# Latent attention: turned probability tiles moved inside SBUF in four transfers each, in place of a write to DRAM and a read

## The chip, the cores and the metric

One core of one Trainium2 chip. Times are device microseconds of one execution of the whole program; the number that counts is the median over the runs shown. A profiled execution is one more run, with the hardware profiler on.

## What is computed

The program runs a chain of four blocks over 2048 tokens of width 128, all in float32: a state space block, a local transformer of two layers, a latent attention and a mixture of experts. The change touches the third. Cut to what matters, it is:

```
c_q, c_kv = h @ w_down_q.T, h @ w_down_kv.T            # (1, 2048, 64) each
q, k, v = per head of 16: c @ w_up.T                   # heads of 64
scores = einsum('bhqd,bhkd->bhqk', rope(q), rope(k)) / sqrt(64)
attn = softmax(scores)                                 # over all 2048 keys
out = einsum('bhqk,bhkd->bhqd', attn, v)
out = out @ w_out.T + residual
```

For each of 16 heads there is a 2048 x 2048 matrix of probabilities. For the product with v the keys have to lie on the partitions, while the scores come out with the queries there, so each tile of probabilities has to be turned.

## The kernel before, in words

`latent_attention` (L1360 on) has two blocks of engine programs behind a normalising stage. The first (L1472) makes the lowered tensor `c`, the values, and the keys and queries of the first pair of heads. The second (L1819) is the latent loop. It has 64 units (`UNITS`, 16 heads by 4 chunks of 512 queries); a unit U has four tiles r = 0 to 3 of 128 queries, so tile G = 4U + r. All engines run the same nest: a hardware loop of four passes over i, unrolled inside over two `turn`s, four j and two w; w is U's parity. Between passes each engine jumps back to the start of its body.

For tile G the work goes like this.

- PE: `score_pair` (L1630) makes the scores of tile G + 1 for 2048 keys in two halves, each when ACT has read that half of the score banks; `turn_tiles` (L1650) turns 4 of the 16 key blocks of tile G by matmul (the "near" ones); then a quarter of a `mix` (L1684), values times turned probabilities.
- DVE: `row_max` (L1662) over each half of the scores of G + 1; then `turn_blocks` (L1769) turns the other 12 key blocks of tile G (the "far" ones) in squares of 32 x 32, into `blocks[:, r]`.
- ACT: `exps` (L1675), then `copy_tiles` (L1657) of the near part.
- SP: carries the far part to its place. The 32 x 32 turn leaves key 32j + a of query group i on partition 32i + a. `write_blocks` (L1779) writes `blocks[:, r]`, 128 partitions of 6144 bytes, to a DRAM tensor `bounce`; `read_blocks` (L1784) reads it back in another order, 128 partitions of four runs of 1536 bytes, into `far[:, w, 4r:4r+4]`, where partition 4a + j holds key block row (a, j).

The buffers set the order. `blocks` has one place for each r: DVE's `turn_blocks` waits at L1772 until the write of the same r, one unit earlier, has landed (`written[r]`). `far` has two places, by w. The mixes of unit U (tiles r = 0 to 2 take two to eight of the key pairs, L1817) read what unit U - 2 left in `far[:, w]`; with the last of them PE raises `mix_done`, and only then may SP refill that place. So the tiles of U are mixed two units on. SP's program per unit (L1825 to L1841) is an order written out by hand: wait for the reads of the unit two back, write tile 0, read tile 3 of the unit before; wait for an output and load the next 64 KB mixer (`load_mixer`, L1431); write tile 1; wait for `mix_done`; read tile 0; then write 2, read 1, write 3, read 2. A read waits for its own write to land (L1785). PE waits for `landed[w]` ahead of a unit's first mix (L1912), and ahead of an `output` (L1715) for up to four semaphores (L1918 to L1921).

Ahead of the loop `load_front` (L1444, running beside the normalising stage) fills `far` and half of `bounce` with zeros from `near`, eleven transfers of 768 KB, so that the first mixes and reads find something; SP waits for them at L1486 to L1489. Behind the loop PE finishes the last two units (L1936 to L1954): a `mix_far` over the first 12 sixteenths of `far[:, 1]` waits for tiles 0 to 2, one over the last four for tile 3 (`tail_landed`).

Of the kernel before, what the change touches and what calls it, by code (L numbers as in the profile page):

```python
# [6 lines left out]
F32 = mybir.dt.float32  # L7
# [5 lines left out]
P = 128  # L13
# [1333 lines left out]
PAIRS_G = HEADS_G // 2  # L1347
QW = 4 * P
UNITS = HEADS_G * NC
RT = 4  # L1350
# [6 lines left out]
RUN = FAR * 32  # L1357


def latent_attention(nc, dram, const, x, acc):  # L1360
# [6 lines left out]
    with Space(nc, "g") as sp:  # L1367
        c = sp.sb("c", [P, S])
        waves = sp.sb("waves", [P, HALVES, 2, QH])
        blocks = sp.sb("blocks", [P, RT, 4, FAR, 32])  # L1370
# [6 lines left out]
        near = sp.sb("near", [P, 2, NEAR, QW])  # L1377
        far = sp.sb("far", [P, 2, RT * 4, FAR, 32])
# [10 lines left out]
        mixed = sp.sb("mixed", [P, QW])  # L1389
        scaled = sp.sb("scaled", [P, 2, RT * D])  # L1390
        exchanged = sp.sb("exchanged", [P, 2, CH])
        bounce = nc.dram_tensor("bounce", (2 * RT, P * 4 * RUN), F32).ap()
        score = sp.ps("score", [P, 4, CH])
        mix_ps = sp.ps("mix_ps", [P, CH])
        turned = sp.ps("turned", [P, CH])
# [1 line left out]
        m = {n: sp.sem("m_" + n) for n in  # L1397
             ("w_loaded0", "w_loaded1", "first_full", "first_free", "k_first", "q_first", "score_done", "maxes",
              "front_loaded", "waves_loaded", "sides_set", "first_turned", "hT_ready", "down_done", "c_ready", "doubled",
              "v_done", "v_copied", "m_done", "m_copied", "q_placed", "k_placed", "rows_set",  # L1400
              "exp_done", "turn_done", "near_copied", "blocks_turned", "written0", "written1", "written2", "written3", "landed0",
              "landed1", "mix_done", "mixed_ready", "out_full", "out_taken", "added", "piece_full", "piece_taken",
              "parts_ready", "order", "near_read", "zeroed", "values_set", "rescaled", "halves_added", "floor_ready",
              "gap_ready", "fall_ready", "weighted_ready", "total_ready", "inverse_ready", "combined", "mixer_loaded0",
              "mixer_loaded1", "mixers_stored", "tail_landed", "exchanged")}
        mixer_loaded = [m["mixer_loaded0"], m["mixer_loaded1"]]
        w_loaded = [m["w_loaded0"], m["w_loaded1"]]
        written = [m["written0"], m["written1"], m["written2"], m["written3"]]
        landed = [m["landed0"], m["landed1"]]
        def projected(out, turn, kind, swap, cols):  # L1410

            rows = (slice(64, P), slice(0, 64))[kind]
# [31 lines left out]
        def load_front(sync):  # L1444
            for d, n in ((norm, "g_norm"), (w_down, "w_down")):
                sync.dma_start(d, dram[n]).then_inc(m["front_loaded"], 16)
            load_w(sync, 0, 0)
            load_w(sync, 1, 1)
            sync.dma_start(waves[:], dram["g_waves"]).then_inc(m["waves_loaded"], 16)
            for d, n in ((w_v, "w_v"), (w_o, "w_o")):  # L1450
                sync.dma_start(d, dram[n]).then_inc(m["sides_set"], 16)
            clear_retired(sync)
            sync.wait_ge(m["zeroed"], 1)
            for w in range(2):
                for r in range(RT - w):
                    sync.dma_start(far[:, w, 4 * r:4 * r + 4], near[:].rearrange("p a t n -> p (a t n)")
                                   [:, 0:4 * RUN]).then_inc(landed[w], 16)
            for r in range(RT):
                sync.dma_start(bounce[4 + r].rearrange("(p x) -> p x", p=P), near[:].rearrange("p a t n -> p (a t n)")
                               [:, 0:4 * RUN]).then_inc(written[r], 16)  # L1460

        def set_front(pool):
            nc.gpsimd.memset(near[:], 0.0).then_inc(m["zeroed"], 1)
# [8 lines left out]
        with nc.Block() as block:  # L1472
            down_ps = (turned, mix_ps)

            @block.sync
            def _(sync):
                sync.wait_ge(m["m_copied"], 4)
                sync.dma_start(stored_mixers.rearrange("h p n -> p h n"), mixers).then_inc(m["mixers_stored"], 16)
                sync.wait_ge(m["mixers_stored"], 16)
                load_mixer(sync, 0, 1)  # L1480
                sync.wait_ge(m["v_copied"], 4)
                for k in range(4):
                    sync.dma_start(values[k:P:4, NEAR:].rearrange("p t c -> p (t c)"), spread_values[32 * k:32 * k + 32])\
                        .then_inc(m["values_set"], 16)
                sync.wait_ge(m["values_set"], 64)
                for w in range(2):  # L1486
                    sync.wait_ge(landed[w], 64 - 16 * w)
                for r in range(RT):
                    sync.wait_ge(written[r], 16)  # L1489
                sync.wait_ge(w_loaded[1], 16)  # L1490
                sync.wait_ge(mixer_loaded[0], 16)

# [276 lines left out]
        def turn_blocks(dve, r, G):  # L1769

            dve.wait_ge(m["exp_done"], 2 * G + 2)
            dve.wait_ge(written[r], 4 * (G - r) + 16)  # L1772
            for half in range(2):
                at = half * 2 * CH + TURN * P
                ins = nc.vector.transpose(blocks[:, r, :, REST * half:REST * (half + 1)].rearrange("p j t c -> p t j c"),  # L1775
                                          probs[:, r % 2, at:at + REST * P].rearrange("p (t j a) -> p t j a", j=4, a=32))
            ins.then_inc(m["blocks_turned"], 1)

        def write_blocks(sync, w, r, G):  # L1779
            sync.wait_ge(m["blocks_turned"], G + 3)  # L1780
            sync.dma_start(bounce[4 * w + r].rearrange("(p x) -> p x", p=P),
                           blocks[:, r].rearrange("p j t c -> p (j t c)")).then_inc(written[r], 16)

        def read_blocks(sync, w, r, G, signal=None):  # L1784
            sync.wait_ge(written[r], 4 * (G - r) + 32)  # L1785
            sync.dma_start(far[:, w, 4 * r:4 * r + 4].rearrange("p i t c -> p i (t c)"),
                           bounce[4 * w + r].rearrange("(i p x) -> p i x", i=4, p=P)).then_inc(signal or landed[w], 16)

        def exchange(act, n, k):
            act.wait_ge(m["piece_taken"], n + 1)  # L1790
# [28 lines left out]
        with nc.Block() as block:  # L1819

            @block.sync
            def _(sync):
                with sync.Fori(0, PAIRS_G // 2) as i:
                    for turn in range(2):
                        g = 2 * i + turn  # L1825
                        for j in range(NC):
                            for w in range(2):
                                U = 8 * g + 2 * j + w
                                G, H = 4 * U, 8 * g + 2 * j
                                sync.wait_ge(landed[w], 64 * (4 * g + j + 1))  # L1830
                                write_blocks(sync, w, 0, G)
                                read_blocks(sync, 1 - w, 3, G - 1)
                                sync.wait_ge(m["out_full"], H + 1 + w)
                                load_mixer(sync, 1 - w, 2 * (2 * i + turn + (j + 3) // NC) + w)
                                write_blocks(sync, w, 1, G + 1)
                                sync.wait_ge(m["mix_done"], U + 1)
                                read_blocks(sync, w, 0, G)
                                if j == 0 and w == 0:
                                    sync.wait_ge(m["piece_full"], 4 * g + 1)
                                    load_w(sync, turn, g + 2)  # L1840
                                write_blocks(sync, w, 2, G + 2)  # L1841
                                read_blocks(sync, w, 1, G + 1)
                                write_blocks(sync, w, 3, G + 3)
                                read_blocks(sync, w, 2, G + 2)
                read_blocks(sync, 1, 3, 4 * UNITS - 1, m["tail_landed"])
                sync.wait_ge(m["tail_landed"], 16)
                for w in range(2):
                    sync.wait_ge(mixer_loaded[w], 16 * (UNITS // 2 + 1 - w))
                    sync.wait_ge(w_loaded[w], 16 * (PAIRS_G // 2 + 1))
# [34 lines left out]
            def _(pe):  # L1884
# [5 lines left out]
                with pe.Fori(0, PAIRS_G // 2) as i:  # L1890
                    for turn in range(2):
                        g = 2 * i + turn
                        for j in range(NC):
                            for w in range(2):
                                U = 8 * g + 2 * j + w
                                for r in range(RT):
# [12 lines left out]
                                    pe.wait_ge(m["near_copied"], G + 1)  # L1909
                                    turn_tiles(pe, r)  # L1910
                                    if r == 0:
                                        pe.wait_ge(landed[w], 64 * (4 * g + j + 1))  # L1912
                                    if r == 3:
                                        pe.wait_ge(m["mixed_ready"], U + 2)
                                        pe.wait_ge(m["near_copied"], 4 * U + 1)
# [22 lines left out]
                pe.wait_ge(m["mixed_ready"], UNITS + 1)  # L1938
                pe.wait_ge(mixer_loaded[0], 16 * (UNITS // 2 + 1))
                output(pe, mixer_now[0])  # L1940
                pe.wait_ge(landed[0], 64 * (4 * PAIRS_G + 1))
                mix(pe, 0, range(2, 8))
                pe.wait_ge(m["mixed_ready"], UNITS + 2)
                pe.wait_ge(m["out_taken"], UNITS + 2)
                output(pe, mixer_now[1])
                pe.wait_ge(m["near_copied"], 4 * UNITS + 1)
                mix(pe, 1, range(0, TURN))
                pe.wait_ge(landed[1], 64 * (4 * PAIRS_G + 1) - 16)
                mix_far(pe, 1, slice(0, 12), False)
                pe.wait_ge(m["tail_landed"], 16)  # L1950
                mix_far(pe, 1, slice(12, 16), True).then_inc(m["mix_done"], 1)
                pe.wait_ge(m["mixed_ready"], UNITS + 3)
                pe.wait_ge(m["out_taken"], UNITS + 3)
# [578 lines left out]
```

## Time and profile before

| what | us |
|---|---|
| median of 3 runs | 1995.36 |
| lowest and highest of them | 1994.33, 1996.09 |
| the profiled execution, its own time | 2000.96 |
| its span in the profile | 1999.0 |
| PE busy in the span | 1845.0 |
| DVE busy | 1583.9 |
| ACT busy | 1390.2 |
| POOL busy | 1028.8 |

Over the span 454.04 MB were moved by DMA: 230.86 MB were read from HBM and 206.83 MB written. An engine's busy time is the time that its instructions took; PE counts matmuls, whose ends are modelled, and PEld its weight loads, which run beside them. SPq stands for SP's issuing of DMA transfers. An idle time is put down to what released the instruction behind it; "issue" means that nothing the profile shows did. The DMA share is the mean busy share of the core's 16 DMA engines; it can come out a little above 1 in a short window.

### The profile page before, as it was taken

The page shows a single profiled execution, that of the slowest core. Times are in us where ns is not written, and L with a number is a line of the kernel's source. Part 1 is how long each engine was busy: PE and PEld are TensorE (multiplying, and loading weights), DVE is VectorE, ACT ScalarE, POOL GpSimd, SP SyncE. Part 2 cuts the span into 40 slices and gives each one's busy share as a digit, 9 for nine tenths or more (in the row PEclk, how much of TensorE's full clock was granted, in tenths as well). Part 3 has the DMA queues.
Part 4 walks back from the last instruction along what each step waited for, and adds up shares of the span by engine and source line. Part 5 has one row for each costly group of instructions (what it writes and reads, how often), then busy time and mean ns, then how long its engine had stood idle before and what let it go on. Part 6 is the DMA issues. An engine that isn't in the chain of part 4 may idle for free. (4 is left out here: it accounts for less than half of the span.)

```text
span 1999.0 us, 34934 instructions
## 1 busy us (share of the span) xinstructions
PE 1845.0 (92%) x11066; PEld 897.4 (45%) x11066; DVE 1583.9 (79%) x2378; ACT 1390.2 (70%) x2776; POOL 1028.8 (51%) x1027
## 2 busy tenths in 40 slices
PE   5767998889868999999999998999999999999798
PEld 2553585558543334333343343333433433433456
DVE  6788865786556888888889887888988888888455
ACT  6555784478436887887887886788787778878221
POOL 0637742674216566556646645655654664665100
PEclk9898899999978999999999999999999999999799
DMA  1100302030064999998999998999999899999253
GB/s 39 67 1 6 83 3 75 6 79 6 14 248 159 332 344 336 341 348 300 345 340 332 334 340 307 329 330 348 336 337 330 311 344 335 342 348 331 88 124 69
DMA packets 201589, 454.04 MB, mean 227 GB/s; under 512 B 12064, under 2 KB 159264, under 8 KB 200256
## 3 DMA queue, kind: packets, MB, share of 16 engines
q1 hardware_dynamic: 201408, 451.76, 65.0%
q8 instruction: 97, 1.59, 0.3%
q14 instruction: 84, 0.69, 0.1%
HBM read 230.86 MB, written 206.83 MB: 219 GB/s over the span
## 5 line engine op out<-in xcount | busy, mean ns | idle before, releaser
L1665 DVE TENSOR_REDUCE g.lowest<-g_score 128x1 f32<-128x1024 f32 x514 | 606.0, 1220 | 164.6 <-PE g_score L1635 164.6
L1679 ACT ACTIVATE g.probs<-g_score,g.lowest 128x1024 f32<-128x1024 f32 x514 | 567.9, 1109 | 209.3 <-DVE g.lowest L1665 207.6
L1635 PE MATMUL g_score<-g.keys,g.queries 64*128 64x512 f32 x2056 | 508.2, 613 | 20.9 <-issue 12.2
L1775 DVE STREAM_TRANSPOSE g.blocks<-g.probs 128x768 f32<-128x768 f32 x512 | 467.1, 951 | 0.9
L1695 PE MATMUL g_mix_ps<-g.far,mid.y_tok 128*64 128x512 f32 x1560 | 378.3, 606 | 0.0
L1635 PEld LDWEIGHTS g_score<-g.keys,g.queries 64*128 64x128 f32 x2056 | 182.1, 188 | 290.2 <-ACT g.probs L1679 164.7
L1735 POOL TENSOR_TENSOR g.scaled<-g.scaled,g.coef 128x1024 f32<-128x1024 f32 x66 | 125.1, 1896 | 257.2 <-ACT g.scaled L1727 257.2
L1655 PEld LDWEIGHTS g_turned<-top.ident,g.probs 128*128 128x128 f32 x1024 | 107.8, 141 | 196.3 <-issue 195.5
L1655 PE MATMUL g_turned<-top.ident,g.probs 128*128 128x128 f32 x1024 | 168.9, 288 | 0.0
L1424 POOL TENSOR_TENSOR g.queries<-mid.y_tok,g.exchanged 64x512 f32<-64x512 f32 x128 | 162.2, 1267 | 9.8
L1695 PEld LDWEIGHTS g_mix_ps<-g.far,mid.y_tok 128*64 128x64 f32 x1560 | 95.0, 136 | 146.0 <-issue 145.9
L1659 ACT ACTIVATE g.near<-g_turned 128x512 f32<-128x512 f32 x256 | 151.9, 593 | 0.0
L1791 ACT ACTIVATE g.exchanged<-mid.y_tok 32x1024 f32<-32x1024 f32 x129 | 136.0, 1054 | 14.2 <-issue 11.1
L1695 PE MATMUL g_mix_ps<-g.near,mid.y_tok 128*64 128x512 f32 x528 | 128.5, 608 | 0.0
L1766 POOL TENSOR_TENSOR g.coef<-g.fall,g.inverse 128x8 f32<-128x8 f32 x65 | 13.1, 202 | 198.9 <-DVE g.inverse L1762 193.2
L1679 ACT ACTIVATION_READ_ACCUMULATOR g.probs<-g_score,g.lowest 128x1 f32 x514 | 100.7, 196 | 0.0
L1738 POOL TENSOR_TENSOR g.scaled<-g.scaled 128x512 f32<-128x512 f32 x66 | 84.3, 1277 | 5.2
L1741 POOL TENSOR_TENSOR top.x_tok<-top.x_tok,g.scaled 128x512 f32<-128x512 f32 x66 | 83.7, 1268 | 5.2
L1419 POOL TENSOR_TENSOR g.keys<-mid.y_tok,g.exchanged 64x512 f32<-64x512 f32 x64 | 81.4, 1272 | 5.0
L1799 POOL TENSOR_TENSOR mid.y_tok<-mid.y_tok,g.waves 128x512 f32<-128x512 f32 x64 | 80.1, 1272 | 0.4
L1799 POOL TENSOR_TENSOR g.exchanged<-g.exchanged,g.waves 128x512 f32<-128x512 f32 x64 | 80.0, 1270 | 0.0
L1727 ACT ACTIVATE g.scaled<-g_side 128x1024 f32<-128x1024 f32 x67 | 68.8, 1026 | 14.6 <-PE g_side L1719 14.6
(373 smaller groups left out, 2845.2 us busy)
## 6 DMA issues: line engine op xcount, KB each, us to landing
g.far<-bounce SPq DMA_DIRECT2D x257, 768.0 KB, 7.1
bounce<-g.blocks SPq DMA_DIRECT2D x256, 768.0 KB, 7.1
e.share<-shares SPq DMA_DIRECT2D x8, 1024.0 KB, 17.7
g.far<-g.near SPq DMA_DIRECT2D x7, 768.0 KB, 13.3
lt.early<-turns SPq DMA_DIRECT2D x2, 2048.0 KB, 9.4
lt.early<-la0.v SPq DMA_DIRECT2D x6, 512.0 KB, 9.4
lt.early<-la1.v SPq DMA_DIRECT2D x6, 512.0 KB, 10.0
bounce<-g.near SPq DMA_DIRECT2D x4, 768.0 KB, 18.4
```

The costliest lines, as they stand in the source:

```text
L1424: return engine.tensor_tensor(queries[half * 64:half * 64 + 64, turn, head, at * width:(at + 1) * width], first[head * 64:head * 64 + 64], ...
L1635: nc.tensor.matmul(score[:, 2 * pair + odd], queries[rows, turn, head, cols], keys[rows, turn, head, pair * CH:(pair + 1) * CH], start=Tru ...
L1655: ins = nc.tensor.transpose(turned[:, to:to + P], probs[:, r % 2, at:at + P], ident[:])
L1659: nc.scalar.activation(near[:, w, :, r * P:(r + 1) * P], turned[:].rearrange("p (t n) -> p t n", n=P), ACT.Copy)\
L1665: nc.vector.tensor_reduce(lowest[:, unit, half, r:r + 1], score[:, 2 * half:2 * half + 2].rearrange("p b n -> p (b n)"), AX.X, ALU.max, ne ...
L1679: nc.scalar.activation(probs[:, r % 2, half * 2 * CH:(half + 1) * 2 * CH], score[:, 2 * half:2 * half + 2].rearrange("p b n -> p (b n)"), ...
L1695: ins = nc.tensor.matmul(out, values[:, at], moving, start=(k == 0), stop=(k == T // 2 - 1))
L1735: nc.gpsimd.tensor_tensor(parts, parts, coef[:, unit].unsqueeze(3).broadcast_to([P, 2, RT, D]), ALU.mult)\
L1738: nc.gpsimd.tensor_tensor(scaled[:, 0], scaled[:, 0], scaled[:, 1], ALU.add).then_inc(m["halves_added"], 1)
L1775: ins = nc.vector.transpose(blocks[:, r, :, REST * half:REST * (half + 1)].rearrange("p j t c -> p t j c"), probs[:, r % 2, at:at + REST * ...
L1791: nc.scalar.activation(exchanged[32 * k:32 * k + 32], raw[32 * (k ^ 1):32 * (k ^ 1) + 32], ACT.Copy)\
L1799: nc.gpsimd.tensor_tensor(part, part, waves[:, 2 * at:2 * at + 2, swap], ALU.mult)\
```

## The change

A turned tile now goes from `blocks` straight to `far`. For each of the four query groups i there is one transfer: 32 source partitions (32i to 32i + 31) with 6144 bytes each, to all 128 partitions of `far[:, w, 4r + i]` with 1536 bytes each. `bounce` and its semaphores are gone. `sent[r]` counts the four transfers of a tile (4 x 16); DVE waits for it before it turns into `blocks[:, r]` again, and PE before it mixes. Since the transfer writes `far` directly, all of a unit's sends but that of the tile before wait for `mix_done`. The counters start at 80 (`PRIMED`), with the zero fills and an increment by SP.

```diff
-        bounce = nc.dram_tensor("bounce", (2 * RT, P * 4 * RUN), F32).ap()
...
             sync.wait_ge(m["zeroed"], 1)
-            for w in range(2):
-                for r in range(RT - w):
-                    sync.dma_start(far[:, w, 4 * r:4 * r + 4], near[:].rearrange("p a t n -> p (a t n)")
-                                   [:, 0:4 * RUN]).then_inc(landed[w], 16)
+            zeros = near[:].rearrange("p a t n -> p (a t n)")[:, 0:4 * RUN]
             for r in range(RT):
-                sync.dma_start(bounce[4 + r].rearrange("(p x) -> p x", p=P), near[:].rearrange("p a t n -> p (a t n)")
-                               [:, 0:4 * RUN]).then_inc(written[r], 16)
+                sync.dma_start(far[:, 0, 4 * r:4 * r + 4], zeros).then_inc(m["far_zeroed"], 16)
+            for r in range(RT - 1):
+                sync.dma_start(far[:, 1, 4 * r:4 * r + 4], zeros).then_inc(sent[r], 16)
+            sync.dma_start(blocks[:, RT - 1], zeros).then_inc(sent[RT - 1], 16)
...
-                for w in range(2):
-                    sync.wait_ge(landed[w], 64 - 16 * w)
+                sync.wait_ge(m["far_zeroed"], 64)
                 for r in range(RT):
-                    sync.wait_ge(written[r], 16)
+                    sync.wait_ge(sent[r], 16)
+                for r in range(RT - 1):
+                    sync.sem_inc(sent[r], PRIMED - 16)
...
             dve.wait_ge(m["exp_done"], 2 * G + 2)
-            dve.wait_ge(written[r], 4 * (G - r) + 16)
+            dve.wait_ge(sent[r], 16 * (G - r) + PRIMED)
...
-        def write_blocks(sync, w, r, G):
-            sync.wait_ge(m["blocks_turned"], G + 3)
-            sync.dma_start(bounce[4 * w + r].rearrange("(p x) -> p x", p=P),
-                           blocks[:, r].rearrange("p j t c -> p (j t c)")).then_inc(written[r], 16)
-
-        def read_blocks(sync, w, r, G, signal=None):
-            sync.wait_ge(written[r], 4 * (G - r) + 32)
-            sync.dma_start(far[:, w, 4 * r:4 * r + 4].rearrange("p i t c -> p i (t c)"),
-                           bounce[4 * w + r].rearrange("(i p x) -> p i x", i=4, p=P)).then_inc(signal or landed[w], 16)
+        def send_blocks(sync, w, r):
+            for i in range(4):
+                sync.dma_start(far[:, w, 4 * r + i], blocks[32 * i:32 * i + 32, r]).then_inc(sent[r], 16)
...
                                 G, H = 4 * U, 8 * g + 2 * j
-                                sync.wait_ge(landed[w], 64 * (4 * g + j + 1))
-                                write_blocks(sync, w, 0, G)
-                                read_blocks(sync, 1 - w, 3, G - 1)
+                                sync.wait_ge(m["blocks_turned"], G + 2)
+                                send_blocks(sync, 1 - w, 3)
                                 sync.wait_ge(m["out_full"], H + 1 + w)
                                 load_mixer(sync, 1 - w, 2 * (2 * i + turn + (j + 3) // NC) + w)
-                                write_blocks(sync, w, 1, G + 1)
                                 sync.wait_ge(m["mix_done"], U + 1)
-                                read_blocks(sync, w, 0, G)
+                                send_blocks(sync, w, 0)
                                 if j == 0 and w == 0:
                                     sync.wait_ge(m["piece_full"], 4 * g + 1)
                                     load_w(sync, turn, g + 2)
-                                write_blocks(sync, w, 2, G + 2)
-                                read_blocks(sync, w, 1, G + 1)
-                                write_blocks(sync, w, 3, G + 3)
-                                read_blocks(sync, w, 2, G + 2)
-                read_blocks(sync, 1, 3, 4 * UNITS - 1, m["tail_landed"])
-                sync.wait_ge(m["tail_landed"], 16)
+                                sync.wait_ge(m["blocks_turned"], G + 4)
+                                send_blocks(sync, w, 1)
+                                sync.wait_ge(m["blocks_turned"], G + 5)
+                                send_blocks(sync, w, 2)
+                sync.wait_ge(m["blocks_turned"], 4 * UNITS + 2)
+                send_blocks(sync, 1, 3)
+                for r in range(RT):
+                    sync.wait_ge(sent[r], 64 * UNITS + PRIMED)
...
                                     if r == 0:
-                                        pe.wait_ge(landed[w], 64 * (4 * g + j + 1))
+                                        for k in range(RT):
+                                            pe.wait_ge(sent[k], 64 * U + PRIMED - 64)
...
-                pe.wait_ge(landed[0], 64 * (4 * PAIRS_G + 1))
+                for k in range(RT):
+                    pe.wait_ge(sent[k], 64 * (UNITS - 1) + PRIMED)
                 mix(pe, 0, range(2, 8))
...
-                pe.wait_ge(landed[1], 64 * (4 * PAIRS_G + 1) - 16)
+                for k in range(RT - 1):
+                    pe.wait_ge(sent[k], 64 * UNITS + PRIMED)
                 mix_far(pe, 1, slice(0, 12), False)
-                pe.wait_ge(m["tail_landed"], 16)
+                pe.wait_ge(sent[RT - 1], 64 * UNITS + PRIMED)
```

## Rows read from the trace of the kernel before

**Rows 1.** The page, the span in 40 slices of 50 us, busy tenths.
```profile
PE   5767998889868999999999998999999999999798
...
DMA  1100302030064999998999998999999899999253
```

**Rows 2.** Windows: us; busy of PE, PEld, DVE, ACT, POOL; PEclk, DMA share, GB/s.
```profile
720.00:820.00 100.00, 100.00 (x532) 40.05 (x530) 87.83 (x96) 82.17 (x136) 56.47 (x61) 1.00 0.97 342
...
1220.00:1320.00 100.00, 94.64 (x482) 37.47 (x479) 80.72 (x88) 75.91 (x125) 48.73 (x55) 0.97 0.89 315
```

**Rows 3.** Groups by line, PE, 620 to 1846 us: busy, mean ns, idle before.
```profile
L1635 PE MATMUL g_score<-g.keys,g.queries 64*128 64x512 f32 x2048 | 504.4, 611 | 12.6 <-issue 12.2 <-ACT g.probs L1679 0.4
L1695 PE MATMUL g_mix_ps<-g.far,mid.y_tok 128*64 128x512 f32 x1536 | 373.0, 606 | 0.0
```

**Rows 4.** The page, costliest groups, DVE's transposes: busy, mean ns, idle before.
```profile
L1775 DVE STREAM_TRANSPOSE g.blocks<-g.probs 128x768 f32<-128x768 f32 x512 | 467.1, 951 | 0.9
```

**Rows 5.** Waits of SP's DMA queue: us in total, times, longest us.
```profile
SPq L1786 <- DMA bounce<-g.blocks: 374.8, 179, 5.1
```

**Rows 6.** Windows as in rows 2, three stretches of transfers: 64 rows, 128 rows, 32 rows.
```profile
232.00:236.00 4.00, 4.00 (x30) 2.86 (x28) 0.99 (x3) 3.64 (x15) 1.04 (x1) 0.50 1.04 238
236.00:240.00 4.00, 3.60 (x33) 2.26 (x36) 2.43 (x7) 3.04 (x15) 1.71 (x2) 0.50 0.98 211
...
582.00:586.00 4.00, 2.74 (x24) 2.44 (x28) 0.12 (x2) 1.54 (x2) 0.00 (x0) 0.50 1.02 427
...
606.00:607.00 1.00, 0.00 (x0) 0.00 (x0) 1.00 (x3) 0.00 (x0) 0.93 (x2) 1.00 0.55 138
```

**Rows 7.** Timeline, SP's issues of moves inside SBUF: start us, us.
```profile
228.23 0.60 SPq L773 DMA_DIRECT2D lt.early<-la0.v  x1
...
604.91 2.43 SPq L1483 DMA_DIRECT2D mid.y_tok<-mid.y_tok  x4
```

**Rows 8.** Timeline, PE, two mixes of a unit and an output: start us, us.
```profile
1005.80 1.94 PE L1695 MATMUL g_mix_ps<-g.far,mid.y_tok 128*64 128x512 f32 x8
1007.67 1.16 PE L1719 MATMUL g_side<-top.upto,g.mixed 64*128 64x128 f32 x16
...
1015.44 1.94 PE L1695 MATMUL g_mix_ps<-g.far,mid.y_tok 128*64 128x512 f32 x8
```

**Rows 9.** Timeline, DVE's transposes in the unit behind: tiles 0, 1 and 3.
```profile
1025.23 1.81 DVE L1775 STREAM_TRANSPOSE g.blocks<-g.probs 128x768 f32<-128x768 f32 x2
...
1030.42 1.83 DVE L1775 STREAM_TRANSPOSE g.blocks<-g.probs 128x768 f32<-128x768 f32 x2
...
1040.11 1.81 DVE L1775 STREAM_TRANSPOSE g.blocks<-g.probs 128x768 f32<-128x768 f32 x2
```

**Rows 10.** Timeline, SP, the read behind the mix in rows 8.
```profile
1017.50 0.37 SPq L1786 DMA_DIRECT2D g.far<-bounce  x1
```

**Rows 11.** DMA issues: count, KB each, median us from issue to landing.
```profile
mid.y_tok<-mid.y_tok SPq DMA_DIRECT2D x4, 96.0 KB, 2.4
```

**Rows 12.** Instructions that write lt.early, SP: duration ns min/median/max, first and last start.
```profile
L773 SPq DMA_DIRECT2D lt.early<-la0.v x5: 572/1356/1788, 227.0 to 237.5; - x5
```

**Rows 13.** Timeline, PE's first scores behind the front block.
```profile
614.16 3.79 PE L1635 MATMUL g_score<-g.keys,g.queries 64*128 64x512 f32 x8 [8.30 <-PEq L1472]
```

**Rows 14.** Timeline, SP and PE behind the loop.
```profile
1841.51 0.37 SPq L1786 DMA_DIRECT2D g.far<-bounce  x1
...
1848.35 5.53 SPq L1786 DMA_DIRECT2D g.far<-bounce  x2
...
1855.71 5.35 PE L1707 MATMUL g_mix_ps<-g.far,mid.y_tok 128*64 128x384 f32 x48
```

**Rows 15.** Timeline, PE, the first scores behind each of the three back-edges.
```profile
926.37 3.68 PE L1635 MATMUL g_score<-g.keys,g.queries 64*128 64x512 f32 x8 [3.16 <-issue]
...
1234.45 3.79 PE L1635 MATMUL g_score<-g.keys,g.queries 64*128 64x512 f32 x8 [5.37 <-issue]
...
1542.06 3.78 PE L1635 MATMUL g_score<-g.keys,g.queries 64*128 64x512 f32 x8 [3.71 <-issue]
```

More of the change, by code:

```diff
@@ L1400, in latent_attention @@
               "v_done", "v_copied", "m_done", "m_copied", "q_placed", "k_placed", "rows_set",
-              "exp_done", "turn_done", "near_copied", "blocks_turned", "written0", "written1", "written2", "written3", "landed0",
-              "landed1", "mix_done", "mixed_ready", "out_full", "out_taken", "added", "piece_full", "piece_taken",
+              "exp_done", "turn_done", "near_copied", "blocks_turned", "sent0", "sent1", "sent2", "sent3", "far_zeroed",
+              "mix_done", "mixed_ready", "out_full", "out_taken", "added", "piece_full", "piece_taken",
               "parts_ready", "order", "near_read", "zeroed", "values_set", "rescaled", "halves_added", "floor_ready",
               "gap_ready", "fall_ready", "weighted_ready", "total_ready", "inverse_ready", "combined", "mixer_loaded0",
-              "mixer_loaded1", "mixers_stored", "tail_landed", "exchanged")}
+              "mixer_loaded1", "mixers_stored", "exchanged")}
         mixer_loaded = [m["mixer_loaded0"], m["mixer_loaded1"]]
         w_loaded = [m["w_loaded0"], m["w_loaded1"]]
-        written = [m["written0"], m["written1"], m["written2"], m["written3"]]
-        landed = [m["landed0"], m["landed1"]]
+        sent = [m["sent0"], m["sent1"], m["sent2"], m["sent3"]]
+        PRIMED = 80
         def projected(out, turn, kind, swap, cols):
```

## The prediction

> **What bounds the kernel now.** I began with the slices of the span: from slice 13 to 37 of 40, about 620 to 1846 us, the latent loop, PE and DMA both stand at nine tenths or more [rows 1]. Two resources look full, so the next question is which one the other waits for. In windows of 100 us PE is busy all the time, at full clock; only the three windows that hold a back-edge of the hardware loop are lower, the lowest at 94.64 [rows 2]. Grouped by line over the loop, PE's scores sit idle 12.6 us in all, 12.2 of it put down to "issue", and the mixes that read the moved tiles 0.0 [rows 3]. DVE's transposes, which wait until a tile's buffer is free, sit idle 0.9 us over 512 of them [rows 4]. The one long wait for the bounce is SP's own, a read behind its write: 374.8 us [rows 5]. So the bounce is busy, but no compute engine waits for it. PE is the bound; DMA runs in its shade. A cheaper transfer has nothing to give in steady state. It can take away, if it outgrows its cover.
>
> **The bytes.** A tile is 768 KB, 786 thousand bytes, written once and read once. The new kernel moves it once, without DRAM. This halves the bytes; as none of them is on the path, it is worth 0 in the loop. The cover is PE's work on one unit of four tiles: 1226 us over 64 units, 19.1 us each.
>
> **The rate of the new transfer.** No row shows 32 source rows going to 128. Transfers from 128 SBUF rows, the zero fills, ran at 427 GB/s at a DMA share of 1.02 [rows 6]: 1.9 us a tile. Moves from 64 rows to 64 in the first layer ran at 238 and 211 GB/s with the engines just as busy [rows 6]: 225 GB/s, 3.5 us a tile. So half the rows had half the rate. If it halves again with 32 rows, 112 GB/s, a tile takes 7.0 us. The nearest row by its source is that of four moves of 32 rows to 32, at 606 us: 138 GB/s, but with the engines busy 0.55 of the time [rows 6], so 250 GB/s while they worked; SP fed them no faster, taking 2.43 us to issue four of 96 KB [rows 7]. That row speaks against a second halving, so I take 225 GB/s, 3.5 us a tile, and keep 1.9 and 7.0 as the ends.
>
> The Trainium skill, "SBUF — State Buffer", section "Door 1: The DMA port swizzle", says that 32 neighbouring partitions reach only 8 of the 16 DMA ports, the same as 64 do. It is a rule against this change, as every transfer then reads through half of the ports; by its figures, an estimate, a tile takes 786 KB / 218 GB/s = 3.6 us in place of 1.8, a unit 14.4 us, which the cover still holds, so that the sum would be 0; by the halving that the rows alone would suggest it would not be. The rows agree with the rule as far as 64 partitions (225 against 427 GB/s).
>
> **Does the cover hold?** Per unit: 4 x 3.5 = 14.0 us, and 0.3 for the mixer's 64 KB at that rate: 14.3 of 19.1 us. Above (19.1 - 0.3) / 4 = 4.7 us a tile (167 GB/s) it breaks. The order changes too: a tile no longer leaves its buffer as soon as it is turned, but only when the far buffer's mix is over, so tiles 0, 1 and 2 leave in a bunch. In the unit shown that mix ends on PE at 1017.38 (1015.44 + 1.94), and SP's next issue stands at 1017.50 [rows 8, 10]. DVE turns into the same buffers again at 1025.23 (tile 0), 1030.42 (tile 1) and, for tile 3, 1040.11: 7.7, 12.9 and 22.6 us later [rows 9]. A 96 KB move landed 2.4 us after its issue [rows 11]; less 0.4 for its bytes, 2.0 us is fixed. So the four tiles land 5.5, 9.0, 12.5 and 16.0 us after 1017.50, each ahead of DVE; the tightest is tile 0, by 2.2 us. Queued behind DVE's wait are the row maxima of the tile after next, and ACT's exp and PE's scores wait for those. PE's own need comes later: a unit's tiles are mixed two units on, a whole unit and more after that issue.
>
> **SP.** It goes from 8 tile transfers in a unit to 16. A move inside SBUF took 0.60 us to issue in a queue with room [rows 7], a bounce read 0.37 [rows 10]. With the mixer's load, 17 x 0.6 = 10.2 of 19.1 us. From above: such issues had a median of 1.36 us in a queue full of 512 KB pieces [rows 12]. I take 0.6, as the four small ones took that as well; a full queue only means that DMA sets the pace. Behind SP's new wait for the mix stand only sends and the load of w, which is wanted most of a pair later; the mixer's load goes ahead of it.
>
> **PE's waits.** One semaphore becomes four ahead of a unit's first mix. The output at 1007.67 also waits for four, and starts 1.87 us after a mix of 1.94 us [rows 8]: PE's sequencer takes met waits while matmuls run. Cost 0; without that cover, three waits of some hundredths of a us, 64 times, a few us.
>
> **Ahead of the loop and behind it.** The zero fills go from eleven to eight. SP's last move there lands by 604.91 + 2.43 + 2.4 = 609.7 [rows 7, 11], and PE, held by the stage's barrier, starts at 614.16 [rows 13]; SP isn't last: 0. Behind the loop, the reads of tiles 2 and 3 are issued from 1848.35 on, the last by 1853.88, and PE goes into the far mix at 1855.71 without an idle time shown [rows 14]: the old tail is hidden. In the new one tile 0 may leave at 1841.5 [rows 14], so all four land by 1841.5 + 14.0 + 2.0 = 1857.5; tile 3 is read after the three quarters of that mix that don't need it, near 1859.7. At 1.9 or 3.5 us a tile: 0.
>
> **The sum** is 0 on the profiled execution's 2000.96 us (span 1999.0), which stands 5.6 us above the median of the runs shown, 1995.36. I forecast 1995 us.
>
> **Rivals.** About 0.2%, 4 us, is what a measurement of this kernel can tell from no change.
>
> *Half the rows again, half the rate: slower.* The place is the DMA engines between a unit's mix and DVE's next transposes; it decides from 4.7 us a tile. At 112 GB/s a unit takes 28.0 + 0.3 us against 19.1, and 64 of them add 589: 2584. For it: 427 to 225 GB/s from 128 to 64 rows. Against it: the share of 0.55 beside 138 GB/s.
>
> *SP as the pace: slower.* If 1.36 us is the issue's own price, 17 x 1.36 = 23.1 us a unit, 4.0 more, 64 times: 2251. Against it: 0.60 us for each of the small moves.
>
> *The back-edges: faster.* All that PE waits for is three jumps: idle for 3.16, 5.37 and 3.71 us, each with the first scores behind it in 3.7 to 3.8 us [rows 15] in place of half of that, as the clock falls (the mean granted in such a window is 0.97 [rows 2]). That is 12.2 + 3 x 1.9 = 17.9 us. "Issue" there I take for code being fetched by DMA, past the data. With half the bytes it may meet less: at half the idle time and no drop, 6.1 + 5.7 = 11.8 us less, 1983.5. But the bunch of tiles 0 to 2 starts only a step ahead of the jump, so it may meet as much, or more: as long an idle again at each is 12 us more, 2007.
>
> *The change does nothing to DMA.* Were the transfers cut so that DMA is as busy as before, the time is 1995 too; this is inside the forecast.
>
> **Chances.** Forecast (hidden on both sides) 0.55. Shorter back-edges 0.18. Longer back-edges, or a small wait of DVE for tile 0: 0.08. A rate past the cover 0.15, SP as the pace 0.04. So faster 0.18, same 0.55, slower 0.27. The range runs from 1983, the shorter back-edges, to 2030, which takes in the longer ones and a rate just past the cover: 35 us over 64 units is 0.55 us each, 4.84 us a tile. The two large cases, 0.19, stay outside. The forecast's own range is 1991 to 1999.
>
> **What would show it.** Right: the loop's bytes down to half; PE at 100 in the windows between back-edges; far mixes idle 0.0; DVE's transposes idle under 5 us in all; DMA share in the loop near 14.3/19.1 = 0.75 at about 170 GB/s (a share near 0.4 would mean that the rate of 128 rows holds). Wrong: a share of 1.0 with transposes idle for microseconds each and a span hundreds of us longer (the rate); SP's issues back to back at over 1.2 us with a DMA share well below 1 (the issue); or PE's three gaps, 12.2 us now, changed by more than 4 us.

## The result, and the profile after

| | before | after |
|---|---|---|
| median of 5 runs each, us | 1994.33 | 1985.22 |
| lowest and highest, us | 1992.01, 1996.09 | 1984.72, 1989.45 |
| the profiled execution, us | 2000.96 | 1989.45 |
| its span, us | 1999.0 | 1987.4 |

The ratio is 0.996, with a 95% interval of 0.9946 to 0.9975. On another occasion, beside other experiments, the same two kernels stood at 1997.46 and 1985.47: 0.9932, 0.9912 to 0.9953. So the change gains some 0.4 to 0.7%, 9 to 12 us. That is little, but it is more than the 0.2% which count as no change here, and the forecast was "no change".

Where to look first is the steady state, since most of the bytes move there. These are the slices of the span after, which answer to [rows 1]:

```profile
PE   5777898989868999999999999999999999999798
...
DMA  1100302021043676776767766767676676776353
```

DMA is down from nine tenths and more to six or seven, PE is as full as it was. The windows of 100 us, beside [rows 2] (columns as there):

```profile
720.00:820.00 100.00, 100.00 (x530) 39.99 (x528) 87.82 (x96) 81.92 (x135) 56.42 (x62) 1.00 0.72 175
1220.00:1320.00 100.00, 98.11 (x507) 38.42 (x504) 86.18 (x94) 81.16 (x136) 54.23 (x59) 1.00 0.69 168
```

Between jumps PE was busy for 100 of 100 us before, and it still is: there the halved bytes bought nothing. In the window with a jump it went from 94.64 to 98.11 us, at a granted clock of 1.00 in place of 0.97. PE's groups over the loop, beside [rows 3]:

```profile
L1634 PE MATMUL g_score<-g.keys,g.queries 64*128 64x512 f32 x2050 | 503.4, 609 | 6.9 <-issue 6.5 <-ACT g.probs L1678 0.4
...
L1694 PE MATMUL g_mix_ps<-g.far,mid.y_tok 128*64 128x512 f32 x1560 | 377.4, 605 | 0.0
```

The mixes that read the moved tiles still wait for nothing. What changed is the scores' idle time put down to "issue": 12.2 us before, 6.5 now (12.4 and 6.3 in a second profile of each). It lies, as before [rows 15], at the three jumps of the hardware loop. PE's first scores behind each, in the timeline:

```profile
928.11 3.05 PE L1634 MATMUL g_score<-g.keys,g.queries 64*128 64x512 f32 x8 [2.32 <-issue]
...
1232.60 1.99 PE L1634 MATMUL g_score<-g.keys,g.queries 64*128 64x512 f32 x8 [1.88 <-issue]
...
1536.43 3.68 PE L1634 MATMUL g_score<-g.keys,g.queries 64*128 64x512 f32 x8 [2.29 <-issue]
```

Idle for 2.32, 1.88 and 2.29 us in place of 3.16, 5.37 and 3.71, and behind the second jump the scores ran at full pace (1.99 us); behind the other two still not (3.05 and 3.68).

To see how much of the whole gain that is, cut the span into stages by the starts of a few instructions. The loop runs from the first start of the scores to the last; both stand in one row of the answer on the tile `g_score` (minimum/median/maximum of one in ns, first and last start). Before:

```profile
L1635 PE MATMUL g_score<-g.keys,g.queries x2056: 589/589/1219, 614.2 to 1842.7; 64*128 64x512 f32 x187
```

After:

```profile
L1634 PE MATMUL g_score<-g.keys,g.queries x2056: 588/589/1219, 616.9 to 1836.1; 64*128 64x512 f32 x187
```

The front is from the start of the latent stage (POOL's first zero fill of `near`) to the first score; the experts are what follows the latent attention.

| stage, us | before | before, again | after | after, again |
|---|---|---|---|---|
| stages ahead of the latent attention | 566.0 | 566.3 | 570.9 | 563.5 |
| front | 48.2 | 48.3 | 46.0 | 45.2 |
| loop | 1228.5 | 1228.1 | 1219.2 | 1217.6 |
| behind the loop | 24.3 | 24.7 | 24.3 | 24.3 |
| experts | 132.0 | 128.5 | 127.0 | 127.6 |

The stages ahead run the same code in all four and still differ by 7.4 us: that is scatter. Two differences hold in both pairs: the loop is shorter by 9.3 and 10.5 us, the front by 2.2 and 3.1. For the first pair, 9.3 + 2.2 + 5.0 in the experts, less 4.9 ahead, is the 11.6 us between the spans.

### The profile page after: what moved, and what is told of

Its sections match the earlier page's. It is cut to its first block and busy times, and to the rows that moved or that the text cites. A ratio compares the mean times of both kernels' runs of the same rounds, so it can differ in the third digit from the quotient of the medians.

```text
span 1987.4 us, 35423 instructions
## 1 busy us (share of the span) xinstructions
PE 1843.7 (93%) x11066; PEld 897.7 (45%) x11066; DVE 1583.3 (80%) x2378; ACT 1389.9 (70%) x2776; POOL 1028.9 (52%) x1027
## 3 DMA queue, kind: packets, MB, share of 16 engines
HBM read 28.75 MB, written 2.36 MB: 16 GB/s over the span
## 5 line engine op out<-in xcount | busy, mean ns | idle before, releaser
L1784 ACT ACTIVATE g.exchanged<-mid.y_tok 32x1024 f32<-32x1024 f32 x129 | 136.0, 1054 | 12.4 <-issue 9.4
## 6 DMA issues: line engine op xcount, KB each, us to landing
lt.early<-turns SPq DMA_DIRECT2D x2, 2048.0 KB, 10.2
```

What stands on the lines that cost most here:

```text
L1784: nc.scalar.activation(exchanged[32 * k:32 * k + 32], raw[32 * (k ^ 1):32 * (k ^ 1) + 32], ACT.Copy)\
```

## The experiments

**No jump at all.** The hardware loop is unrolled, in the kernel before and in the one after, in each engine's program:

```diff
-                with sync.Fori(0, PAIRS_G // 2) as i:
+                for i in range(PAIRS_G // 2):
```

Expected of the kernel before, unrolled: 

> The kernel before with the loop's four passes written out one behind the other, so that no engine jumps back. Theory J (the gain of the change lies in the three jumps, where code is fetched past the data transfers): the jumps cost 19.7 us before, so about 1975 us, and the same as the changed kernel written out. Rival K (the gain lies elsewhere: the front's fewer zero fills, the tail, contention all along): also lower, but the gap of 9 us to the changed kernel written out stays.

Expected of the changed kernel, unrolled: 

> The changed kernel with the four passes written out. Theory J: its jumps cost 10.5 us, so about 1975 us, within 3 us of the kernel before written out. Rival K: about 1966 us, 9 us under the kernel before written out.

Measured: 1980.61 us and 1974.67, beside 1996.47 for the kernel before in the same group (ratios 0.9923, 0.9903 to 0.9943, and 0.9889, 0.9871 to 0.9906). The loop takes 1209.0 us in the one and 1208.8 in the other. The scores' row of the kernel before, unrolled:

```profile
L1635 PE MATMUL g_score<-g.keys,g.queries 64*128 64x512 f32 x2040 | 497.3, 606 | 0.4 <-ACT g.probs L1679 0.4
```

No "issue" is left. Without jumps the loop costs the same by either way of moving the tiles, so all that the change gains in the loop it gains at the jumps. Three jumps cost 1228.5 - 1209.0 = 19.5 us before and 1219.2 - 1208.8 = 10.4 after. The changed kernel unrolled is the fastest version found. The 5.9 us that remain between the two unrolled kernels lie outside the loop, and are more than the 3 that theory J allowed: in the two profiles the front took 47.9 and 46.1 us, the experts 131.0 and 126.1.

**Half of the bounce.** In the kernel before, tiles 0 and 2 stay where they are; only 1 and 3 go through DRAM. `read_blocks` gets the same three lines with its own semaphore. The output then lacks the far part of half the tiles.

```diff
+            if r % 2 == 0:
+                sync.sem_inc(written[r], 16)
+                return
             sync.dma_start(bounce[4 * w + r].rearrange("(p x) -> p x", p=P),
```

> The kernel before, with tiles 1 and 3 of each unit bounced through DRAM and tiles 0 and 2 not moved at all (their far parts stay zero, so the output leaves them out); everything else runs as before. DMA share in the loop falls from 0.95 to about 0.5, with DRAM still in it and SP's order kept. Theory J: the jumps cost what they cost in the changed kernel or less, 1983 to 1988 us. Rival K2 (it is DRAM traffic as such, or SP's old order, that makes the jumps dear): 1992 us or more.

Measured: 1986.71 us (0.9949, 0.9931 to 0.9968), the loop 1218.6 us, PE idle at the jumps for 1.94, 2.09 and 2.12 us. Half the traffic through DRAM does the same as none. So it isn't the path from SBUF to SBUF as such that helps.

**More traffic, placed by order.** The changed kernel with two writes of 768 KB to DRAM in each unit, behind the sends of tiles 3 and 2:

```diff
+        def more(sync, k, U):
+            sync.wait_ge(m[f"more{k}"], 16 * U + 16)
+            sync.dma_start(spill[k], waves[:].rearrange("p a s n -> p (a s n)")[:, 0:4 * RUN]).then_inc(m[f"more{k}"], 16)
...
                                 send_blocks(sync, 1 - w, 3)
+                                more(sync, 0, U)
...
                                 send_blocks(sync, w, 2)
+                                more(sync, 1, U)
```

> The changed kernel with two more transfers per unit that carry nothing needed: 768 KB from 128 rows of a constant tile to DRAM, one behind the sends of tile 3 and one behind those of tile 2. DMA share in the loop rises from 0.70 to about 0.9. Theory J: the jumps' idle time rises from 6.5 us towards 12 us, 1988 to 1994 us. Rival K: the transfers are hidden and the time stays at 1985 us.

Measured: 1985.87 us (0.994, 0.9919 to 0.996), idle 2.36, 1.99 and 2.49 us. The mean DMA share rose to 0.93 and the jumps stayed short. That went against the theory as it had been put: the mean over the loop isn't what counts. The windows show why. Over 100 us of the loop, and over the idle time of the first jump alone:

```profile
720.00:820.00 100.00, 100.00 (x522) 39.65 (x520) 87.56 (x96) 82.24 (x137) 56.59 (x61) 1.00 0.93 257
...
922.06:924.42 2.36, 0.00 (x1) 0.01 (x1) 0.92 (x2) 0.90 (x3) 0.03 (x1) 1.00 0.88 214
```

At the jump the share was 0.88: the two added writes nearest to it were issued by SP at 913.92 and 929.48, and in between the sends were in flight. So the next runs put traffic right at the jump.

**Traffic at the jump.** The changed kernel; ACT issues two transfers of 768 KB to a DRAM tensor that nothing reads, once in a pass, one tile ahead of the jump. Their source is a table in SBUF (writes, the diff below), a table in DRAM (copies), or one row of 6 KB of the first (the control).

```diff
+                                    if turn == 1 and j == NC - 1 and w == 1 and r == 3:
+                                        for k in range(2):
+                                            act.wait_ge(m[f"extra{k}"], 16 * i + 16)
+                                            act.dma_start(spill[k], waves[:].rearrange("p a s n -> p (a s n)")[:, 0:4 * RUN]).then_inc(m[f"extra{k}"], 16)
```

Copies: 

> The changed kernel with two copies of 768 KB from DRAM to DRAM, once in each of the four passes, issued by ACT one tile ahead of the jump, so that they are in flight while the engines jump; their data is used by nothing. Theory J (the code that is fetched at a jump comes late when the transfers beside it read from HBM): the idle time at the three jumps goes back from 6.5 to 10 us or more, the time up by 4 to 9 us. Rival J2 (it is the number of bytes in flight that counts, read or written): the same here, and in the run with writes as well. Rival K (the jumps take what they take, the 12.2 was chance or has another cause): idle stays at 6 to 7 us, time within 2 us.

Writes: 

> As the run with copies, but the two transfers of 768 KB go from SBUF to DRAM: no read from HBM is in flight at the jump. Theory J: idle at the three jumps stays at 6 to 7.5 us, time within 2 us of the changed kernel. Rival J2: back to 10 us or more, as with the copies. Rival K: 6 to 7 us, as with the copies.

The control: 

> As the run with two writes of 768 KB ahead of each jump, with the same two issues by ACT at the same place, but one source row of 6 KB each. Theory J2 (the data in flight at the jump hold up the fetch of code): idle at the three jumps back to 6 to 7 us, time that of the changed kernel within 2 us (1985 to 1988). Rival A (it was ACT's added instructions that delayed the jump, not the data): idle stays at about 10 us, time near 1995 us.

| run | median, us | PE idle at the jumps, us | loop, us |
|---|---|---|---|
| changed kernel, again | 1985.47 | 2.18, 1.97, 2.11 | 1217.6 |
| two rows of 6 KB | 1985.58 | 2.47, 2.01, 2.21 | 1217.8 |
| two writes of 768 KB | 1995.16 | 3.48, 3.46, 3.39 | 1227.7 |
| two copies of 768 KB | 1999.95 | 4.87, 4.99, 5.04 | 1229.5 |

Data in flight at the end of each pass undo the gain: 9.7 us lost with the writes, 14.5 with the copies, where 4 to 9 had been expected (10.1 and 11.9 us in the loop). The control, with the same instructions at the same place and hardly any data, loses nothing. That the writes count as well speaks for rival J2, bytes in flight, and against reads alone. The share of the DMA engines while PE is idle at a jump, in windows cut to that time (columns as in [rows 2]), is what sorts the runs. The kernel before, first and second jump:

```profile
923.21:926.37 3.16, 0.00 (x1) 0.01 (x1) 0.92 (x2) 0.90 (x3) 0.03 (x1) 1.00 1.03 368
1229.08:1234.45 5.37, 0.01 (x1) 0.01 (x1) 0.93 (x2) 1.84 (x4) 0.00 (x0) 0.93 1.04 395
```

The changed kernel, the first jump:

```profile
925.79:928.11 2.32, 0.00 (x1) 0.01 (x1) 0.93 (x2) 0.90 (x3) 0.03 (x1) 1.00 0.86 214
```

With two writes, the first jump:

```profile
920.70:924.18 3.48, 0.00 (x1) 0.00 (x1) 0.93 (x2) 0.91 (x3) 0.04 (x1) 0.91 0.93 216
```

With two copies, the second:

```profile
1234.60:1239.59 4.99, 0.00 (x1) 0.01 (x1) 0.92 (x2) 0.90 (x3) 0.00 (x0) 1.00 1.03 354
```

Read the second column, the idle time, against the last but one. All jumps of the runs named here:

| DMA share while PE is idle | PE idle, us | runs |
|---|---|---|
| 0.40 to 0.41 | 1.6 to 1.7 | 128 source rows (below; at its third jump PE waited for ACT as well) |
| 0.60 to 0.65 | 1.9 to 2.1 | half of the bounce |
| 0.72 to 0.78 | 2.1 to 2.2 | cover (below; two of its jumps) |
| 0.82 to 0.92 | 1.9 to 2.5 | changed kernel, twice; added writes behind the sends; control; added zero fills (below) |
| 0.93 | 3.4 to 3.5 | two writes at the jump |
| 0.99 to 1.04 | 3.2 to 5.4 | before, twice; two copies at the jump |

Up to a share of 0.92 the jump costs some 2 us, whatever moves; with the engines full it costs 3.2 to 5.4. The bytes a second don't sort them: the writes at the jump ran at 216 GB/s, as the changed kernel's own sends did, and cost 1.2 us more. From 0.92 to 0.93 is too small a step to lay all of that on the share. Those writes went through ACT's queue, beside SP's, so two queues were loaded; that isn't told apart here.

**128 source rows in place of 32.** One line of the changed kernel:

```diff
-                sync.dma_start(far[:, w, 4 * r + i], blocks[32 * i:32 * i + 32, r]).then_inc(sent[r], 16)
+                sync.dma_start(far[:, w, 4 * r + i], blocks[:, r, i]).then_inc(sent[r], 16)
```

> The changed kernel with each of the four transfers of a tile taken from all 128 source rows, 1536 bytes of each, in place of 32 rows of 6144 bytes; bytes, destination, issues and semaphores are the same, the probabilities land in another order. By the prediction's ends (1.9 us a tile from 128 rows at 427 GB/s, 3.5 from half the ports): DMA share in the loop 7.9 / 19.1 = 0.41 in place of 0.70, and the time the same within 3 us, as the rate is hidden behind PE's work. If the share stays near 0.70, the 3.3 us a tile are not due to the 32 source rows. If the time falls by more than 3 us, the rate was not hidden: by the jumps' rule (less data in flight there) at most 2 us more could come.

Measured: 1982.9 us (0.9916, 0.9886 to 0.9946). A window of the loop, and the first jump:

```profile
720.00:820.00 100.00, 100.00 (x532) 39.96 (x528) 87.81 (x96) 81.92 (x135) 56.46 (x61) 1.00 0.50 175
...
926.07:927.75 1.68, 0.00 (x1) 0.01 (x1) 0.93 (x2) 0.90 (x3) 0.03 (x1) 1.00 0.40 137
```

The same 175 GB/s keep the engines busy for 0.50 of the time in place of 0.72. With 19.0 us a unit and 0.3 us for the mixer that is (0.50 x 19.0 - 0.3) / 4 = 2.3 us a tile, against (0.70 x 19.0 - 0.3) / 4 = 3.3 us with 32 rows (0.70 is the middle of 0.72 and 0.69). So 32 rows do cost, but 1.4 times and not 1.9; why not more is not shown. And the rate isn't quite hidden: the median is 2.7 us below the control's, within the 3 us written down, but the loop took 1213.4 us, 4 to 6 less than in the two profiles of the changed kernel, for the jumps got shorter again. The bound of 2 us written down for that was too tight. The run prices the 32 rows; its probabilities land in another order and its output is wrong, so it isn't a version to use.

**The cover.** The changed kernel with two more tiles' worth in each unit, sent from 32 source rows to DRAM, at the places of the added writes above:

```diff
+            for i in range(4):
+                sync.dma_start(spill[k, i], waves[32 * i:32 * i + 32].rearrange("p a s n -> p (a s n)")[:, 0:4 * RUN])\
+                    .then_inc(m[f"more{k}"], 16)
```

> The changed kernel with two more tiles a unit sent from 32 source rows each, eight transfers of 192 KB from a constant tile to DRAM, behind the sends of tiles 3 and 2; their data is used by nothing. By the prediction's break-even: at 3.3 us a tile, six tiles and the mixer take 20.1 us of a cover of 19.0 us, so some 1.1 us over 64 units, about 70 us more, near 2055 us, DMA share at 0.95 or more and idle time ahead of DVE's transposes in tens of us. If writes from 32 rows to DRAM are quicker than moves inside SBUF (below 3.0 us a tile) the cover still holds, and the time stays within 5 us of the changed kernel but for the jumps. If it rises although the share stays below 0.9, the break-even was not the engines' rate but the order of the sends or SP's issues (25 of 0.6 us, 15 us of 19).

Measured: 2102.39 us (1.0518, 1.0488 to 1.0547), 117 more than the changed kernel, where 70 had been expected. The loop takes 1333.0 us. DVE's transposes in the page's costliest groups, and a window of the loop:

```profile
L1775 DVE STREAM_TRANSPOSE g.blocks<-g.probs 128x768 f32<-128x768 f32 x512 | 469.1, 954 | 235.0 <-DMA g.far<-g.blocks 229.0
```

```profile
720.00:820.00 100.00, 94.46 (x484) 35.98 (x482) 80.58 (x89) 73.40 (x126) 58.84 (x61) 1.00 0.89 232
```

The wait comes where the prediction put it, at DVE's transposes: 229.0 us of waiting for sends, against 0.9 us of idle time in all [rows 4]. But the DMA engines were busy for 0.89 of the time only: of 1333 / 64 = 20.8 us a unit, 18.5 us. SP had no time left. One unit of its program, up to the first sends of the next:

```profile
1055.42 10.52 SPq L1781 DMA_DIRECT2D g.far<-g.blocks  x12
1065.99 3.15 SPq L1786 DMA_DIRECT2D spill<-g.waves  x4
1069.26 3.04 SPq L1781 DMA_DIRECT2D g.far<-g.blocks  x4
1072.43 3.08 SPq L1786 DMA_DIRECT2D spill<-g.waves  x4
1075.67 0.36 SPq L1432 DMA_DIRECT2D top.upto<-stored_mixers  x1
1076.08 9.33 SPq L1781 DMA_DIRECT2D g.far<-g.blocks  x11
```

The 25 issues take 20.15 of 20.66 us, more than the 19.0 us that a unit takes in the changed kernel. SP's waits for `mix_done`, 315.3 us over 64 units there, come to 14.6 here. So SP was the pace here, the rival that the expectation named last: it put the issues at 0.6 us each, and they took 0.81. Sends stood in SP's one queue behind added transfers and landed too late for the buffer. Whether an issue of 0.8 us is its own price, or is held up by a queue that fills, isn't told apart; with 128 source rows, at a DMA share of 0.50, the sends took 0.61 us in the median, here 0.70. The timeline of DVE shows a long wait in a unit and a short one:

```profile
1062.32 1.84 DVE L1775 STREAM_TRANSPOSE g.blocks<-g.probs 128x768 f32<-128x768 f32 x2 [3.18 <-DMA g.far<-g.blocks]
1066.33 1.82 DVE L1775 STREAM_TRANSPOSE g.blocks<-g.probs 128x768 f32<-128x768 f32 x2
1070.60 1.84 DVE L1775 STREAM_TRANSPOSE g.blocks<-g.probs 128x768 f32<-128x768 f32 x2
1075.59 1.84 DVE L1775 STREAM_TRANSPOSE g.blocks<-g.probs 128x768 f32<-128x768 f32 x2 [0.69 <-DMA g.far<-g.blocks]
```

**The front.** The changed kernel with four zero fills to DRAM behind its eight:

```diff
             sync.dma_start(blocks[:, RT - 1], zeros).then_inc(sent[RT - 1], 16)
+            for r in range(RT):
+                sync.dma_start(spill[r], zeros).then_inc(m["spilled"], 16)
```

> The changed kernel with the four zero fills of 768 KB to DRAM put back ahead of the loop, behind the others, and waited for at the same place as before. If the some 2 us by which the stage ahead of the loop got shorter come from these fills: from the first zero memset to the first loop score back from 46 to 48 us, time up by 2 us. If not (another cause, or scatter): 45 to 46 us again, time the same within 1.5 us.

Measured: 1992.43 us (0.9972, 0.9954 to 0.9989), 6.9 above the control of the same group, and the front 52.0 us, 6.0 more than in the first profile of the changed kernel. Both are about three times what was expected; the run issues twelve fills, one more than the kernel before, and the last four take 4.95 us in place of 4.46. The mechanism is in the timeline, SP's last zero fills and PE's first transposes behind them. Before:

```profile
578.35 4.46 SPq L1459 DMA_DIRECT2D bounce<-g.near  x4
...
583.26 1.94 PE L1499 MATMUL g_side<-top.ident,top.x_tok 128*128 128x128 f32 x8 [17.82 <-PEq L88]
```

After:

```profile
581.27 4.78 ACT L136 ACTIVATE top.x_tok<-mid.y_tok,n1.again 128x128 f32<-128x128 f32 x16 [0.88 <-DVE n1.again L121]
...
583.03 1.11 SPq L1458 DMA_DIRECT2D g.blocks<-g.near  x1
...
586.35 1.94 PE L1498 MATMUL g_side<-top.ident,top.x_tok 128*128 128x128 f32 x8 [16.02 <-PEq L88]
```

With the added fills:

```profile
586.74 4.95 SPq L1461 DMA_DIRECT2D spill<-g.near  x4
...
592.13 1.94 PE L1502 MATMUL g_side<-top.ident,top.x_tok 128*128 128x128 f32 x8 [21.48 <-PEq L88]
```

PE is held by the closing barrier of the normalising stage (L88), and SP issues the fills inside that stage. Before, SP's last issue ends at 582.81 and PE starts 0.45 us later; with the added fills at 591.69, and PE 0.44 us later. After, it ends at 584.14 and PE starts 2.21 us later: there ACT is last, with an end at 586.05, 0.30 us ahead of PE. So issuing eleven fills was on the path, and issuing eight isn't.

## Why the prediction missed its likeliest case

The likeliest case was no change, 1995 us; the time fell by 9 to 12 us. The rival with a chance of 0.18, "the back-edges: faster" at 1983.5, is what happened. Of the gain, 2 to 3 us came from the front, which that rival did not have. The number lay within the range only because the range had been drawn down to that rival.

- **The step that failed: "as none of them is on the path, it is worth 0 in the loop".** It was right between jumps and wrong at them: the idle time there went from 12.2 to 6.5 us, the loop by 9.3. The prediction had seen the three gaps and priced them not far off (half the idle time gone, and the slow scores: 11.8 us; the loop gave 9.3 and 10.5), and then gave the case a small chance, as the bunch of tiles 0 to 2 would meet the jump in place of the bounce. The bunch does meet it, at a share of 0.86; what had been dear was a share of 1.03. Less than full was enough, and the profile of before held the warning: [rows 2] with a share of 0.97 in the loop and the three gaps beside it. In [rows 1], too, PE and DMA are not both at nine tenths in all of those slices: the first is below, and so are three that hold a jump or follow one.
- **The second that failed: "SP isn't last: 0" ahead of the loop.** It looked at the barrier behind SP's last move there and not at the one before, L88, at which the same SP is last. The front got shorter by 2.2 and 3.1 us.
- **The rate held.** 3.5 us a tile was forecast, 3.3 measured; a DMA share of 0.75 at 170 GB/s was forecast, 0.69 to 0.72 at 168 to 175 measured. The Trainium skill, "SBUF — State Buffer", section "Door 1: The DMA port swizzle", says that 32 neighbouring rows reach half of the ports, as 64 do. The measured 3.3 us lie near the 3.6 estimated from its figure, far from the 7.0 of a second halving; the step from 128 rows to 32 was smaller here than that estimate's factor of two, 2.3 to 3.3 us.
- **SP held, with its term too small.** A send took 0.68 us in the median of 1028, but sends behind others took longer: the 16 of the row 1834.82 below took 12.93 us, 0.81 each. With the mixer's load that is some 13.4 us in a unit, where 10.2 had been forecast. It still delayed nothing.
- **PE's four waits, DVE and the tail held.** The far mixes are idle for 0.0 us, as shown above. DVE's transposes and, behind the loop, SP's last sends and PE's last far mix, which starts with no idle time shown (beside [rows 14]):

```profile
L1774 DVE STREAM_TRANSPOSE g.blocks<-g.probs 128x768 f32<-128x768 f32 x512 | 467.0, 950 | 0.9
```

```profile
1834.82 12.93 SPq L1780 DMA_DIRECT2D g.far<-g.blocks  x16
...
1849.10 5.35 PE L1706 MATMUL g_mix_ps<-g.far,mid.y_tok 128*64 128x384 f32 x48
```

- **The break-even was too generous.** It counted the engines' time in a unit, 4.7 us a tile. In the cover run the engines were busy for 18.5 us of a unit, and SP's issues, at 20.15 us, set the pace: that bound was nearer. The prediction had named the tightest deadline of a buffer (tile 0, by 2.2 us), and then took the engines' sum as the bound.

What the jump waits for is argued, not shown: no semaphore stands behind the gap, it vanishes without the jump, it grows with the load on the DMA engines, and the page of the profile lists two DMA queues of kind "instruction", which carry fewer packets without jumps (97 and 100 after, 89 and 74 with that kernel unrolled). The Trainium skill, "Runtime: NRT & Kernel Launch", section "Instruction fetch mechanics", says that a branch to code that isn't held already makes the engine wait until DMA has fetched it, and gives this as a reason for unrolling. The runs agree: the gap is gone in the unrolled loops, and with jumps it is 1.6 us at the least load and up to 5.4 with full engines. What stays open is the experts stage, 1 to 5 us shorter after in all three pairs. DVE's wait there for the loads of `e.share` was 9.6, 7.9 and 9.1 us before, 5.0, 6.4 and 5.4 after, but also 10.5 in the run with the two copies, and what lengthens it isn't known. The edits don't touch it, its times scatter (128.3 to 132.0 us in the profiles of kernels with the bounce, 126.0 to 130.4 in the others), and no run was made for it alone.

## What to carry to other kernels

A transfer that nothing waits for can still cost time, where an engine jumps while the DMA engines are full: cut a window to each such gap and read the DMA share there, not its mean over the loop. Where a loop is short enough in passes, compare with the unrolled kernel first; here that alone gave 15.9 us (0.9923), and together with the change 0.9889. And follow a moved issue to every barrier behind it, the closing one of the stage that it stands in as well as the next.

## What was not expected of the hardware

A jump's idle time is nearly flat over a wide range of loads and then grows: 1.6 us at a DMA share of 0.40, 1.9 to 2.5 at 0.60 to 0.92, up to 5.4 with the engines full. Where it turns isn't shown, as the run at 0.93 also loaded a second queue. And the moment outweighs the amount: two writes of 768 KB ahead of each jump lost 9.7 us, while 128 of them spread over the loop, behind the sends, lost none.
